# Four graph layers on one core: gates moved into the expert loop, and W1 moved behind the hyperedge sums

### What does this kernel compute?

```python
# layer 1
h = relu(gcn_conv(x, W_conv, b_conv))              # 256 -> 128
z = h @ W_lin + b_lin                              # 128 -> 64, no nonlinearity
out = relu(z @ W_dec1 + b_dec1) @ W_dec2 + b_dec2  # 64 -> 128 -> 256
# layer 2 (_hconv: xt = x @ W; sum over edges to hyperedges, * Binv; sum back to nodes, * Dinv; + b)
h = prelu(hconv(x, W1, b1), a)
out = prelu(hconv(h, W2, b2) + x, a)
# layer 3
x3 = (segment_sum(h[src], dst) * rsqrt(deg_in)) @ W_gc + b_gc + feats @ W_res + b_res
vals, idx = top_k(x3 @ Wg + bg, 2);  gates = softmax(vals)
core = sum over the two picks of gate * (gelu(x3 @ w1[e] + b1[e]) @ w2[e] + b2[e])   # 64 experts
y = x3 + core
mean = mean(y, axis=0);  var = mean((y - mean) ** 2, axis=0)
out = (y - mean) * rsqrt(var + eps) * gamma + beta
```

### What was edited?

The two linear steps of layer 1 with nothing between them are joined into one 128 x 128 matrix and one bias, made once by TensorE. W1 is applied in `h1b`, to the turned sum, instead of in `l1`; its result is already turned, so it goes into the product with W2 without another turn. The gates are computed tile by tile in `l3` and scattered with the pick's number; the expert loop multiplies its rows and its bias by them, and adds up its rows. The mean over the nodes is taken from that sum and the sum of x3; x3 is centred before the picks are added. The picks lie in DRAM by node partition (one piece per partition and group), VectorE adds them unscaled, TensorE alone sums the squares, and the join of all engines at the end of this stage is gone.

```diff
-                e.dma_start(picked_rows[:, lo:hi, :, :].rearrange("p t k f -> p t (k f)"),
-                            ybuf[TOP * lo * P:TOP * hi * P, :].rearrange("(t p k) f -> p t (k f)", t=hi - lo, p=P))\
+                e.dma_start(picked_rows[:, lo:hi, :, :].rearrange("p t k f -> p (t k f)"),
+                            ybuf[0:TOP * NP, :].rearrange("(p r) f -> p (r f)", p=P)[:, TOP * lo * F:TOP * hi * F])\
                     .then_inc(S(f"outs_in{g}"), 16)
             for g in range(len(COMBINED)):
...
-            for n in range(2):
-                for t in filter(by_tensor, range(T)):
-                    e.wait_ge(S(("combined", "squared")[n]), group_of(t) + 1)
-                    e.matmul(psum[:, n, 0:F], ones[:, :], (X4[:, t, :], picked_rows[:, t, 1, :])[n], start=(t == 0), stop=False)
-                e.wait_ge(S("sums_added"), n + 1)
-                e.matmul(psum[:, n, 0:F], ones[:, :], added[:, n, :], start=False, stop=True).then_inc(S("bn_summed"), 1)
-            e.wait_ge(S("bn_diagonal"), 1)
-            e.matmul(psum[:, 2, 0:F], ones[:, :], G2[:, :], start=True, stop=True).then_inc(S("bn_spread"), 1)
-            phase_end(e, "combine")
+            e.wait_ge(S("node_sums"), 1)
+            e.matmul(psum[:, 0, 0:F], ones[:, :], V2[:, :], start=True, stop=True).then_inc(S("bn_summed"), 1)
+            for g, (lo, hi) in enumerate(COMBINED):
+                e.wait_ge(S("squared"), g + 1)
+                for t in range(lo, hi):
+                    mm = e.matmul(psum[:, 1, 0:F], ones[:, :], picked_rows[:, t, 1, :], start=(t == 0), stop=(t == T - 1))
+            mm.then_inc(S("bn_summed"), 1)
+            e.wait_ge(S("bn_steps"), 3)
+            e.matmul(psum[:, 2, 0:F], ones[:, :], G2[:, :], start=True, stop=True).then_inc(S("bn_steps"), 1)
...
-                e.wait_ge(S(f"outs_in{g}"), 16)
-                for t in range(lo, hi):
-                    for k in range(TOP):
-                        v = picked_rows[:, t, k, :]
-                        e.activation(v, v, ACT.Copy, scale=gate[:, k, t:t + 1]).then_inc(S("picks_scaled"), 1)
-            for g, (lo, hi) in enumerate(COMBINED):
-                e.wait_ge(S("centred"), g + 1)
+                e.wait_ge(S("combined"), g + 1)
...
         def dve_moe(e, st):
-            e.tensor_tensor(gap, top_val[:, :, 1], top_val[:, :, 0], ALU.subtract).then_inc(S("top_gap"), 1)
-            st.done(e.tensor_scalar(keep, slot, 0.0, None, ALU.is_ge))
-            e.wait_ge(S("top_exp"), 1)
-            st.done(e.tensor_scalar(gap, gate[:, 1, :], 1.0, None, ALU.add))
-            st.done(e.reciprocal(gate[:, 0, :], gap))
-            st.done(e.tensor_tensor(gate[:, 1, :], gate[:, 1, :], gate[:, 0, :], ALU.mult))
-            for k in range(TOP):
-                st.done(e.tensor_tensor(gate[:, k, :], gate[:, k, :], keep[:, k, :], ALU.mult))
             e.wait_ge(S("pool_steps"), PAGE_STEPS * T)
             st.done(e.tensor_tensor(page_expert, page_expert, iota_e[:, :], ALU.mult))
             e.tensor_reduce(ecol[:, 0:1], page_expert, AX.X, ALU.add).then_inc(S("chunk_experts"), 1)
@@ -676,8 +661,15 @@
             e.sem_inc(S("chunk_made"), 2)
             copy_turned(0, 0)
             copy_turned(1, 1)
+            e.wait_ge(S("tile_x4_kept"), past("l3", "x4_kept") + T)
+            st.done(e.tensor_reduce(R2[:, :], X4[:, 0:T - 1, :].rearrange("p t f -> p f t"), AX.X, ALU.add))
+            st.done(e.scalar_tensor_tensor(R2[:, :], X4[:, T - 1, :], valid[:, T - 1:T], R2[:, :], ALU.mult, ALU.add))
+            e.memset(V2[:, :], 0.0).then_inc(S("rows_added"), 1)
             e.wait_ge(S("ids_turned"), 1)
-            e.tensor_copy(pick_of[:, 0:NCH], psum[:, 6, 0:NCH]).then_inc(S("picks_known"), 1)
+            e.tensor_copy(pick_of, psum[:, 6, 0:NCH]).then_inc(S("picks_known"), 1)
+            st.done(e.tensor_copy(gate_of, psum[:, 6, NCH:2 * NCH]))
             turns = e.value_load(nturn[0:1, 0:1], min_val=1, max_val=MAXCH // RING)
             with e.Fori(0, turns) as j:
                 for n in range(RING):
@@ -685,27 +677,38 @@
                     e.wait_ge(S("hidden_summed"), c + 1)
                     copy_turned(c + 2, par)
+                    e.wait_ge(S(f"b2_in{n}"), 16 * j + 16)
+                    carry_wait(e)
+                    e.tensor_scalar(b2s[n], b2s[n], gate_of[:, bass.ds(c, 1)], None, ALU.mult).then_inc(S("bias_scaled"), 1)
+                    e.wait_ge(S("bias_scaled"), c + 1)
                     e.wait_ge(S("chunk_summed"), c + 1)
-                    e.wait_ge(S(f"b2_in{n}"), 16 * j + 16)
                     e.wait_ge(S(f"rows_stored{n}"), 16 * j)
-                    e.tensor_tensor(yout[n], psum[:, 4 + par, 0:F], b2s[n], ALU.add)\
+                    carry_wait(e)
+                    e.scalar_tensor_tensor(yout[n], psum[:, 4 + par, 0:F], gate_of[:, bass.ds(c, 1)], b2s[n], ALU.mult, ALU.add)\
                         .then_inc(S("chunk_made"), 1)
-            st.done(e.tensor_scalar(X4[:, T - 1, :], X4[:, T - 1, :], valid[:, T - 1:T], None, ALU.mult))
+                    e.wait_ge(S("rows_added"), c + 1)
+                    e.wait_ge(S("chunk_made"), c + 3)
+                    carry_wait(e)
+                    e.tensor_tensor(V2[:, :], V2[:, :], yout[n], ALU.add).then_inc(S("rows_added"), 1)
+            e.wait_ge(S("rows_added"), RING * turns + 1)
+            carry_wait(e)
+            e.tensor_tensor(V2[:, :], V2[:, :], R2[:, :], ALU.add).then_inc(S("node_sums"), 1)
+            e.wait_ge(S("bn_summed"), 1)
+            st.done(e.tensor_scalar(G[:, :], psum[:, 0, 0:F], 1.0 / N, None, ALU.mult))
             for g, (lo, hi) in enumerate(COMBINED):
-                e.wait_ge(S("picks_scaled"), TOP * hi)
+                e.tensor_tensor(X4[:, lo:hi, :], X4[:, lo:hi, :], G[:, :].unsqueeze(1).to_broadcast([P, hi - lo, F]), ALU.subtract)\
+                    .then_inc(S("centred"), 1)
+            e.wait_ge(S("centred"), len(COMBINED))
+            for g, (lo, hi) in enumerate(COMBINED):
+                e.wait_ge(S(f"outs_in{g}"), 16)
                 y0, y1 = picked_rows[:, lo:hi, 0, :], picked_rows[:, lo:hi, 1, :]
                 st.done(e.tensor_tensor(y0, y0, y1, ALU.add))
                 e.tensor_tensor(X4[:, lo:hi, :], X4[:, lo:hi, :], y0, ALU.add).then_inc(S("combined"), 1)
             e.wait_ge(S("combined"), len(COMBINED))
-            e.wait_ge(S("bn_summed"), 1)
-            st.done(e.tensor_scalar(G[:, :], psum[:, 0, 0:F], 1.0 / N, None, ALU.mult))
-            e.wait_ge(S("sums_added"), 1)
-            for g, (lo, hi) in enumerate(COMBINED):
-                e.tensor_tensor(X4[:, lo:hi, :], X4[:, lo:hi, :], G[:, :].unsqueeze(1).to_broadcast([P, hi - lo, F]), ALU.subtract)\
-                    .then_inc(S("centred"), 1)
-            e.wait_ge(S("centred"), len(COMBINED))
...
-            steps = 0
-            for n in range(2):
-                for t in range(T):
-                    if by_tensor(t):
-                        continue
-                    v = (X4[:, t, :], picked_rows[:, t, 1, :])[n]
-                    e.wait_ge(S(("combined", "squared")[n]), group_of(t) + 1)
-                    carry_wait(e)
-                    if t == 2:
-                        ins = e.tensor_copy(added[:, n, :], v)
-                    else:
-                        ins = e.tensor_tensor(added[:, n, :], added[:, n, :], v, ALU.add)
-                    steps += 1
-                    ins.then_inc(S("pool_steps"), 1)
-                    e.wait_ge(S("pool_steps"), PAGE_STEPS * T + steps)
-                e.sem_inc(S("sums_added"), 1)
-            e.wait_ge(S("bn_var"), 1)
-            e.tensor_tensor(bn_r[:, 0:KF], bn_r[:, 0:KF], mhalf[:, 0:KF], ALU.pow).then_inc(S("bn_rstd"), 1)
-            phase_end(e, "combine")
+            e.wait_ge(S("bn_steps"), 1)
+            e.tensor_tensor(bn_r[:, 0:KF], bn_r[:, 0:KF], mhalf[:, 0:KF], ALU.pow).then_inc(S("bn_steps"), 1)
...
+            e.transpose(psum[0:HL, 4, 0:P], wln[:, :], identF[:, :]).then_inc(S("dec_turned"), 1)
+            e.wait_ge(S("dec_joined"), 1)
+            e.matmul(psum[:, 4, P:P + HC], wlnT[:, :], wd1[:, :], start=True, stop=True)
+            e.matmul(psum[:, 4, P + HC:P + HC + 1], wd1[:, :], col["lin"][0:HL, :], start=True, stop=True).then_inc(S("dec_turned"), 1)
...
+            def mid(i, par):
+                e.wait_ge(S("tile_gT"), past("h1b", "gT") + i + 1)
+                for h in range(KF):
+                    for k in range(KF):
+                        mm = e.matmul(pT2[:, h * P:(h + 1) * P], wh1[:, k, h * P:(h + 1) * P], tT[:, k, :],
+                                      start=(k == 0), stop=(k == KF - 1))
+                mm.then_inc(S("tile_inner"), 1)
...
-            READY = {"l0": 5, "l1": 6, "h1a": 1, "h1b": 3, "h2a": 1, "h2b": 2}
+            READY = {"l0": 5, "l1": 4, "h1a": 1, "h1b": 3, "h2a": 1, "h2b": 2}
             sums([("l0", XSa, F, False, [
                 (1, turn("l0", "sum_read", "g_turned", pT, G, KF)),
```

(131 more changed lines are left out.)

15 lines of the change are left out of this document (5 added, 10 removed), and 4 rows, old and new, of the table SIGNALS.

### Where does the old version spend its time?

One profiled execution on the slowest core, in us unless ns is written; L12 is line 12 of the kernel. 1 busy time (PEld: TensorE's weight loads), 2 busy tenths in 40 slices (PEclk: granted clock), 3 DMA queues, 4 the chain that ended last, 5 costly groups with the idle time before them and its releaser, 6 DMA issues.

```text
span 2016.0 us, 34272 instructions
## 1 busy us (share of the span) xinstructions
PE 1792.7 (89%) x9562; PEld 1430.6 (71%) x9563; DVE 887.9 (44%) x2701; ACT 498.4 (25%) x1301; POOL 488.4 (24%) x858
## 2 busy tenths in 40 slices
PE   4888885899989999999999999999997899999730
PEld 2455554788778878888878878877775788888620
DVE  7877663444434421123221147766666122222145
ACT  0144444322223321111111111111111223232252
POOL 1121222211111100000000012236666523333244
PEclk7999997899999999999999999999998899999955
DMA  4288999899778868877778888878875799999931
GB/s 131 61 294 296 326 325 357 296 321 322 262 246 268 267 230 290 292 245 241 238 249 289 289 279 290 291 240 258 265 249 188 236 363 375 376 375 374 344 116 63
DMA packets 279218, 545.14 MB, mean 270 GB/s; under 512 B 18215, under 2 KB 201041, under 8 KB 275921
## 3 DMA queue, kind: packets, MB, share of 16 engines
q1 hardware_dynamic: 269280, 525.30, 78.1%
q0 software_dynamic: 8032, 17.60, 2.3%
q10 hardware_dynamic: 1808, 1.08, 0.2%
HBM read 415.19 MB, written 128.72 MB: 270 GB/s over the span
## 4 chain that ended last, share of the span: by engine, by line
PE 79%; DVE 6%; DMA 4%; issue 3%; DVEq 2%; POOL 2%; SPq 2%; ACT 2%; POOLq 0%; ACTq 0%
PE psum L1075 45%; PE psum L1172 8%; PE psum L562 7%; PE psum L572 7%; PE psum L972 3%; PE psum L969 3%; PE psum L991 2%; PE psum L1154 2%; PE psum L554 1%; SPq L798 1%; POOL route L771 1%; DMA route<-expert_rows_in 1%; DMA counts_src_on_rows<-blk 1%; DMA blk<-counts_src_on_rows 1%; DVE digits L1511 1%
## 5 line engine op out<-in xcount | busy, mean ns | idle before, releaser
L1075 PE MATMUL psum<-xsa,blk 128*128 128x512 f32 x2500 | 640.8, 404 | 11.7 <-DVE xsa L1616 10.1
L1075 PEld LDWEIGHTS psum<-xsa,blk 128*128 128x128 f32 x2500 | 457.3, 189 | 99.1 <-issue 12.7
L1075 PE MATMUL psum<-xsb,blk 128*128 128x512 f32 (+1 forms) x1875 | 415.9, 368 | 3.0 <-DVE G L1585 1.2
L1075 PEld LDWEIGHTS psum<-xsb,blk 128*128 128x128 f32 x1875 | 320.7, 189 | 61.2 <-issue 7.3
L1884 POOL TENSOR_SCALAR ve<-mv 128x1 f32<-128x1 f32 x75 | 16.9, 225 | 790.2 <-DVE mv L1592 790.2
L1477 DVE TENSOR_SCALAR onehots<-counts_scratch 128x348 bf16<-128x348 f16 x464 | 161.2, 373 | 84.8 <-issue 46.1
L969 PE MATMUL psum<-onehots 128*128 128x349 bf16 x464 | 146.7, 316 | 39.1 <-DVE onehots L1482 38.5
L972 PE MATMUL psum<-zrow 128*128 128x512 bf16 x464 | 172.6, 382 | 0.0
L562 PE MATMUL psum<-route,expert_weights 128*128 128x128 f32 x1360 | 171.2, 280 | 0.1
L562 PEld LDWEIGHTS psum<-route,expert_weights 128*128 128x128 f32 x1360 | 161.6, 195 | 1.7 <-DVE route L674 0.5
L572 PE MATMUL psum<-expert_weights,route 128*128 128x256 f32 x672 | 159.4, 380 | 0.0
(11 more groups left out here) (309 smaller groups left out, 2072.5 us busy)
## 6 DMA issues: line engine op xcount, KB each, us to landing
blk<-counts_src_on_rows SPq DMA_DIRECT2D x125, 832.0 KB, 4.8
blk<-counts_src_on_rows SPq DMA_DIRECT2D x125, 768.0 KB, 4.5
expert_weights<-in_L_gnn_w SPq DMA_DIRECT2D x176, 512.0 KB, 6.0
blk<-counts_dst_on_rows SPq DMA_DIRECT2D x50, 832.0 KB, 4.5
counts_dst_on_rows<-band_rows SPq DMA_DIRECT2D x25, 1600.0 KB, 8.1
blk<-counts_dst_on_rows SPq DMA_DIRECT2D x50, 768.0 KB, 4.3
counts_src_on_rows<-blk SPq DMA_DIRECT2D x13, 1600.0 KB, 8.7
counts_src_on_rows<-rblk SPq DMA_DIRECT2D x12, 1600.0 KB, 9.8
```

The costliest lines, as they stand in the source:

```text
L1075: mm = e.matmul(o, blk[n][:, k * P:(k + 1) * P], XS[:, k, :, 0:Fw], start=(k == 0), stop=(k == T - 1 and not own), skip_group_check=True)
```

### What were the times without the change?

| | before |
|---|---|
| median of 3 runs | 2021.26 us (2018.48 to 2024.68) |
| profiled execution, its time | 2017.82 us |
| profiled execution, its span | 2016.0 us |
| PE busy | 1792.7 us (89%) |
| PEld busy | 1430.6 us (71%) |
| DVE busy | 887.9 us (44%) |
| ACT busy | 498.4 us (25%) |
| POOL busy | 488.4 us (24%) |
| chain that ended last: PE, DVE, DMA | 79%, 6%, 4% |

### What was predicted before the run?

TensorE was taken to bound all but the tail, with DMA becoming layer 1's bound. Dense steps net about -5 us, tail about -35, row sums and gates about +1: 1982 us predicted, range 1963 to 1998.

### Did it help?

The kernel now needs 2.4% less time.

The changed kernel takes 1971.54 us (median of 4 runs, 1970.57 to 1978.6) against 2022.64 us for the kernel before, run beside it (median of 4): ratio 0.9757, interval 0.9729 to 0.9786. It is faster by 51 us in the medians, and by 47.2 us in the profiled spans (2016.0 to 1968.8).

What follows compares the result with a forecast made beforehand.

Steps and rivals of the forecast that it cites:

- the tail between the expert loop and the output: After the expert loop: early mean, centring hidden behind the gather, output starting near 1946 instead of 1981.20, about -35 us.
- the rate of the transfers in layer 1: Layer 1: DMA, at most 324 GB/s, becomes the bound; an estimated 5.1 us a tile instead of 6.16, saving about 27 us.
- The price of W1 in the hyperedge layer: Hyperedge layer: the W1 product returns at full price, about 0.9 us a tile over 25 tiles, 22 us more.
- The row sums: Ahead of the expert loop: row sums, together with gates per tile, cost about +1 us.

Runs made afterwards that it cites:

- The dense part as a whole: The kernel before with the joined matrix in layer 1 and W1 moved behind the hyperedge sums, gates and tail as before: 2016.17 us, ratio 0.9982.

### Why the prediction came out on the right side, and which of its steps missed

The forecast was 1982 us, 39 us less than before, mostly from the tail. Measured were 1971.54 us, 51 us less. That the sum came this near is in part luck, as its errors went both ways: in the profiles layer 1 gave 16 us more than forecast and the tail 4 more, while 12 us of cost were not in the sum (4 in the hyperedge layer with W1, 4 in the other stages, 3 ahead of and in the expert loop, 1 in the output).

- **The main cause is the tail between the expert loop and the output.** In the profiles it shrank from 77.4 us (last expert row to first output product) to 38.6, 38.8 of the 47.2 us. Layer 1 gave 43.2 us, but 29.8 of these went again in the four hyperedge stages and layer 3. Built into the kernel before by itself, the new loop and tail took 1999.35 us, where that kernel with its main operand at the same place in SBUF took 2039.6 (ratios 0.9897 and 1.0084 to the kernel before, so about 37 us). The forecast of about 35 us here was right in its mechanism: the mean comes from the loop's sums 2 us behind the last row, and centring ends ahead of the first gathered rows.
- **Where those 38.8 us lie.** From the last row to the last add 38.8 us became 30.0 (no scaling by ScalarE, fewer pieces in the gather); from there to the finished sum of squares 29.4 became 4.7 (no chain on GpSimd, no centring in between); from there to the output 9.3 became 3.9 (no join of all engines; the small matmul at 0.70 us instead of 1.22, the granted clock being 0.93 between 1925 and 1934 us, and before, where TensorE had stood idle for 9.25 us, 0.50 between 1965 and 1981). With only the mean put back behind the adds, the tail took 51.8 us and the kernel 1982.12, so 13.2 us of the tail belong to the early mean; the row sums that it needs cost 4.9 us of that again ahead of and in the loop. How the other 25.6 us divide was read from the traces; no run parts them.
- **The step that missed most is the rate of the transfers in layer 1.** The forecast took 324 GB/s as the ceiling, scaling 266 GB/s by its DMA share of 0.82, and so 5.1 us a tile. The tile took 4.49 us, at 366 GB/s and a share of 0.97, with 9.4 us of waits for blocks in all and TensorE busy for 4.1 us of it. The bound did become the DMA; its size was wrong, by 0.6 x 25 = 15 us. About 5 of these were made up for by the other end: the forecast started from 6.16 us, read in the last 62 us of the stage, where the whole stage averages 5.95, so that 35 us were gained here for 27 forecast. The page of the kernel before already shows 374 to 376 GB/s in slices of the expert loop, if for other transfers. So here a share of busy time was not a rate to be scaled up.
- **A second term was left out: the way out of layer 1.** From the last sum of layer 1 to the first of the next stage 19.0 us became 10.9, since turns and products of the last tiles no longer lie there: 8 us.
- **The price of W1 in the hyperedge layer was forecast well**: 0.90 us a tile measured, 0.9 forecast; from its first sum to its last the stage took 182.1 us for 159.7, so 22.4 us more for 22. The sums to hyperedges right behind it, which W1 does not touch, took 3.1 us more.
- **What each dense step is worth.** With the two linear steps joined and W1 left in layer 1, the kernel took 2004.78 us, 15.4 us less than the kernel before run beside it (ratio 0.9923). The dense part as a whole took 2016.17 us; against the kernel before with its main operand at the same place in SBUF (2039.6 us) that is a ratio of 0.9899, about 20 us. So moving W1 added about 5 us, which is within the noise of these ratios (0.002 to either side of each): what layer 1 gains, the hyperedge layer mostly takes back.
- **The row sums were priced too low**, 1 us for 4.2. The sum over 24 tiles ahead of the loop took 10.79 us on VectorE, and the small operation behind it 2.62 us; a copy that TensorE needs stood behind both. But only 1.3 of the 4.2 us are there at the first expert row (38.4 us behind the last sum of layer 3, for 37.1), 2.9 by the second (43.5 for 40.7), and the rest was lost in the loop. In the six builds without row sums the way to the last expert row took 355.2 to 359.3 us, in the five with them 359.6 to 366.4; no run parts the sums ahead of the loop from those in it. The rows of the changed kernel's timeline:

```profile
1553.31 14.32 POOL L746 TENSOR_TENSOR X<-X,bc_bet 128x1280 f32<-128x1280 f32 x5
...
1554.47 10.79 DVE L667 TENSOR_REDUCE R<-X 128x256 f32<-128x6144 f32 x1
...
1565.30 2.62 DVE L668 SCALAR_TENSOR_TENSOR R<-X,valid,R 128x256 f32<-128x256 f32 x1
...
1570.07 3.10 PE L562 MATMUL psum<-route,expert_weights 128*128 128x128 f32 x16 [3.74 <-DVE route L659]
```

  An operation of that size took 0.48 us elsewhere in the trace; here it ended at 1567.92 us, just behind GpSimd's last addition at 1567.63. The Trainium skill says (page "SBUF — State Buffer", section "SBUF: two separate sides") that a VectorE operation with two SBUF inputs and a GpSimd operation that reads SBUF shut each other out of a shared port pair for a whole instruction. The trace agrees for the 2.62 us. In the kernel with the mean taken late, which has no row sums, another small VectorE operation took 5.07 us there instead of 0.34 and ended 0.15 us behind GpSimd's last addition; which points to these additions holding VectorE up with or without the row sums. No run took them away.
- **A cost that nobody had in the sum: the change moved the main operand in SBUF.** It starts 64 bytes later, and the main matmuls went from 226.7 to 228.9 ns. With unused bytes ahead of it, so that it starts 128 bytes past a multiple of 256 as in the kernel before, the changed kernel took 1967.69 us and ratio 0.9721 instead of 0.9757; its stages from layer 1 to layer 3 took 5.1 us less. So the change as written hides about 5 us of its worth, though the intervals of the two ratios just overlap (0.9701 to 0.9741, 0.9729 to 0.9786).

### What carries over to other kernels?

Where a mean over all rows holds up a chain of elementwise work, take it from sums that the producing loop can add up beside its matmuls; here the subtraction (7.10 us) ended 2 us ahead of the first gathered rows, so it cost the tail nothing. When two parts of a change give less apart than together, compare a stage that neither of them touches: here the distance between equal matmuls told that each build had its operands at another place. Before trusting a difference of one per cent between two builds, look at that distance and at the addresses.

### What did the runs show of the hardware that was not expected?

The distance between back-to-back matmuls of 128 x 512 (f32 operands, granted clock 1.00) depends on where the moving operand starts in its partition: 226.7 ns at 128 past a multiple of 256 bytes, 228.9 at 192, 233.3 at 160 and about 232 at 0. Moving it by 32 bytes, with no instruction changed, cost 17.7 us of 2022; in the profiles 13.6 us of that difference lie in the stages from layer 1 to layer 3. The stationary blocks (bytes 42112 and 54912) stayed 128 past a multiple of 256 in all builds, so whether the place itself or the distance to those blocks counts is open; no run moved both. All that lies behind the main operand moved with it by the same bytes, the moving operand of the other stages and the expert weights among them. That the start of the moving operand is what counts is argued from this; no run moved it alone.

The setup ahead of layer 0 differs too, its first sum being read between 369.2 and 380.0 us in the profiles of these builds; what sets that is open. The transfers of blocks reached 366 GB/s in layer 1 where 324 had been taken for their limit.
